# Experts' weights made ready in two pieces of 1024 columns a pair of images, in place of four of 512

## The diff under test

Each matrix is made in two pieces of 1024 columns, in rounds 6/7 and 13/14, with one load buffer of 1024 columns in place of two of 512 and halves of 1024 columns. The loads are issued in rounds 0 and 8, the stores in rounds 8 and 15. `store_halves` and `low_half` are called by `rounds` of SyncE and VectorE.

```diff
--- before.py
+++ after.py
@@ -40,7 +40,7 @@
 TILES_IN_BURST = {}
 TILES_AT = [()] * 5 + [(0,), (1, 2), (3,), (4, 5), (6, 7), (8, 9), (10, 11), (12, 13), (14, 15)] + [()] * 2
 FIRST_TILES = {2: (0, 1), 3: (2, 3), 4: (4, 5, 6), 5: (7, 8, 9), 6: (10, 11, 12), 7: (13, 14, 15)}
-LOAD_AT, HIGH_AT, LOW_AT, STORE_AT = (0, 4, 8, 11), (6, 9, 11, 13), (7, 10, 12, 14), (8, 10, 12, 15)
+LOAD_AT, HIGH_AT, LOW_AT, STORE_AT = (0, 8), (6, 13), (7, 14), (8, 15)
 RESULT_AT = {6: 0, 7: 1, 8: 2, 9: 3, 11: 4, 12: 5, 13: 6, 15: 7}
 STACK = 3 * HD
 SLOTS = 2 * P
@@ -57,7 +57,7 @@
 NH = 2 * NTOP
 GROUPS = 464
 FILL_ROWS = GROUPS // 4
-WCH = 512
+WCH = 1024
 GSTEPS, PSTEPS = 31, 4
 WSCALE = 64.0
 WN = CT * FF
@@ -175,7 +175,7 @@
         ODD = sb("ODD", [P, HW], U32)
         EPS = sb("EPS", [P, 2])
         FILL = sb("FILL", [P, C])
-        WC = [sb(f"WC{i}", [P, WCH]) for i in range(2)]
+        WC = sb("WC", [P, WCH])
         WCH_H, WCH_L = sb("WCH_H", [P, WCH], F16), sb("WCH_L", [P, WCH], F16)
         ONE = sb("ONE", [2, NT], F16)
         GW = sb("GW", [P, CT, NE])
@@ -251,7 +251,7 @@
         logits, counted, gstep, astep, pstep = sem("logits"), sem("counted"), sem("gstep"), sem("astep"), sem("pstep")
         x_out, sent, gated, nought_set = sem("x_out"), sem("sent"), sem("gated"), sem("nought_set")
         sw_in, sw_scaled, sw_hi, sw_lo = sem("sw_in"), sem("sw_scaled"), sem("sw_hi"), sem("sw_lo")
-        wc_in, wc_hi, wc_lo, wc_out = [sem(f"wc_in{i}") for i in range(2)], sem("wc_hi"), sem("wc_lo"), sem("wc_out")
+        wc_in, wc_hi, wc_lo, wc_out = sem("wc_in"), sem("wc_hi"), sem("wc_lo"), sem("wc_out")
         logits_out, counts_out = sem("logits_out"), sem("counts_out")
         small_set, stats_ready = sem("small_set"), sem("stats_ready")
 
@@ -444,15 +444,15 @@
                     store_halves(j, u, STORE_AT.index(s))
                 if s in LOAD_AT:
                     k = LOAD_AT.index(s)
-                    if not (isinstance(j, int) and 2 * j + u == 0 and k < 2):
-                        sp.wait_ge(wc_lo, count(8 * j + 4 * u + k - 1))
-                    sp.dma_start(WC[k % 2][:], (w1, w2)[u][part(j)].rearrange("o p k f -> p (o k f)")[:, part(k, WCH)]
-                                 ).then_inc(wc_in[k % 2], 16)
+                    if not (isinstance(j, int) and 2 * j + u == 0 and k < 1):
+                        sp.wait_ge(wc_lo, count(4 * j + 2 * u + k))
+                    sp.dma_start(WC[:], (w1, w2)[u][part(j)].rearrange("o p k f -> p (o k f)")[:, part(k, WCH)]
+                                 ).then_inc(wc_in, 16)
                 if s == CENTRE_AT + 1:
-                    store_halves(j, u, 3)
+                    store_halves(j, u, 1)
 
             def store_halves(j, u, k):
-                sp.wait_ge(wc_lo, count(8 * j + 4 * u + k + 1))
+                sp.wait_ge(wc_lo, count(4 * j + 2 * u + k + 1))
                 for h, v in enumerate((WCH_H, WCH_L)):
                     sp.dma_start(ws_d[part(j), u, h].rearrange("o p n -> p (o n)")[:, part(k, WCH)], v[:]).then_inc(wc_out, 16)
 
@@ -465,7 +465,7 @@
 
             schedule(sp, front, rounds, lambda s, j, u: None, centre, lambda i, j, u: None, post, shared_weights,
                      lambda i, c: None, lambda f, c: None, results)
-            sp.wait_ge(wc_out, PAIRS * 8 * 16)
+            sp.wait_ge(wc_out, PAIRS * 4 * 16)
             sp.wait_ge(fill_out, 6 * 16)
             sp.wait_ge(y_out, PAIRS * 2 * 16)
             sp.wait_ge(x_out, PAIRS * 16)
@@ -703,9 +703,9 @@
                     inverse(a, (s - 6) // 4)
                 if s in HIGH_AT:
                     k = HIGH_AT.index(s)
-                    act.wait_ge(wc_in[k % 2], 16 * (2 * a + k // 2 + 1))
-                    wait(act, wc_out, 32 * (4 * a + k))
-                    nc.scalar.mul(WCH_H[:], WC[k % 2][:], WSCALE).then_inc(wc_hi, 1)
+                    act.wait_ge(wc_in, 16 * (2 * a + k + 1))
+                    wait(act, wc_out, 32 * (2 * a + k))
+                    nc.scalar.mul(WCH_H[:], WC[:], WSCALE).then_inc(wc_hi, 1)
 
             def tail(i, j, u):
                 if i == 0:
@@ -935,11 +935,11 @@
                 if s % 4 == 3 and s > 4:
                     quarter(a, s // 4 - 1)
                 if s in LOW_AT:
-                    low_half(4 * a + LOW_AT.index(s), LOW_AT.index(s))
+                    low_half(2 * a + LOW_AT.index(s), LOW_AT.index(s))
 
             def low_half(n, k):
                 dve.wait_ge(wc_hi, n + 1)
-                nc.vector.scalar_tensor_tensor(out=WCH_L[:], in0=WC[k % 2][:], scalar=WSCALE, in1=WCH_H[:],
+                nc.vector.scalar_tensor_tensor(out=WCH_L[:], in0=WC[:], scalar=WSCALE, in1=WCH_H[:],
                                                op0=ALU.mult, op1=ALU.subtract).then_inc(wc_lo, 1)
 
             def tail(i, j, u):
```

## The computation

```python
    x = _L0_conv_ref(x, L0_conv_wfilt, L0_conv_conv_w, L0_conv_conv_b, 8)
    t = _to_tokens(x)
    t = t + _L1_attn_ref(_ln_t(t), L1_attn_w_qkv, ..., L1_attn_b_proj)
    t = t + _L1_ffn_ref(_ln_t(t), L1_ffn_gate_w, L1_ffn_w1, L1_ffn_b1, L1_ffn_w2, L1_ffn_b2, L1_ffn_sw1, ...)

    def _ffn(x, w1, b1, w2, b2):
        h = jax.nn.gelu(x @ w1.T + b1, approximate=False)
        return h @ w2.T + b2
    ...
    for e in range(E):
        we = jnp.sum(jnp.where(topk_idx == e, topk_w, 0.0), axis=-1)
        out = out + we[:, None] * _ffn(xt, w1[e], b1[e], w2[e], b2[e])
```

## Where the time went without the edit

| | before |
|---|---|
| median of 3 runs | 2009.99 us (1998.98 to 2013.8) |
| profiled execution, its time / its span | 2012.78 us / 2010.7 us |
| PE (TensorE matmul) busy | 1755.7 us (87%) |
| DVE (VectorE) busy | 1252.8 us (62%) |
| ACT (ScalarE) busy | 897.3 us (45%) |
| POOL (GpSimd) busy | 866.2 us (43%) |
| granted TensorE clock, mean | 0.938 |
| `WC` loads | x64, 256.0 KB each, 4.2 us to landing |
| `ws_d` stores | x128, 128.0 KB each, 1.9 and 2.0 us to landing |

### One profiled run, no edit

The page is one execution under the profiler, slowest core; times in us unless marked ns, Lnnn a source line. Parts: engine busy times, 40 slices in busy tenths (PEclk is TensorE's granted clock), DMA queues, the critical chain, the costliest instruction groups (busy, mean ns, idle before and its releaser), DMA issues. The chain is left out here.

```text
span 2010.7 us, 44734 instructions
## 1 busy us (share of the span) xinstructions
PE 1755.7 (87%) x14152; PEld 1211.4 (60%) x14152; DVE 1252.8 (62%) x3082; ACT 897.3 (45%) x1526; POOL 866.2 (43%) x995
## 2 busy tenths in 40 slices
PE   4666789989989889989889888886999999999997
PEld 2333345555555455555455455565899999998996
DVE  1344667767757757767767756554566666666664
ACT  1233445545545545544544544533344444444443
POOL 1220242542542532542542552452555555555554
PEclk8777889999989989999999998888999999999999
DMA  3303332341441341442332342108422222222322
GB/s 115 81 32 81 87 72 75 85 104 54 89 104 46 85 91 59 91 91 59 91 81 68 72 89 60 49 23 330 103 49 47 50 47 50 50 44 50 47 50 39
DMA packets 126159, 150.12 MB, mean 75 GB/s; under 512 B 18974, under 2 KB 105170, under 8 KB 125648
## 3 DMA queue, kind: packets, MB, share of 16 engines
q1 hardware_dynamic: 99952, 117.34, 22.8%
q0 software_dynamic: 25792, 29.87, 9.1%
q10 hardware_dynamic: 288, 1.22, 0.2%
HBM read 90.63 MB, written 58.19 MB: 74 GB/s over the span
## 5 line engine op out<-in xcount | busy, mean ns | idle before, releaser
L700 ACT ACTIVATE PR<-SC 98x784 f32<-98x784 f32 x256 | 211.1, 825 | 343.7 <-PE SC L1154 343.0
L1361 ACT ACTIVATE H<-hp,B1E 128x256 f32<-128x256 f32 x448 | 212.3, 474 | 338.2 <-PE hp L1498 337.7
L904 DVE TENSOR_REDUCE MX<-SC 98x4 f32<-98x784 f32 x256 | 249.0, 973 | 153.2 <-PE SC L1154 152.9
L1498 PE MATMUL hp<-XT,W1H 128*128 128x256 f16 x1792 | 299.0, 274 | 1.9 <-SPq L1346 1.9
L1498 PE MATMUL hp<-XT,W1L 128*128 128x256 f16 x896 | 245.4, 274 | 0.0
L1508 PE MATMUL yp<-W2H,HH 128*128 x896 | 245.3, 274 | 0.0
L1508 PE MATMUL yp<-W2L,HH 128*128 x896 | 245.3, 274 | 0.0
L1508 PE MATMUL yp<-W2H,HL 128*128 x896 | 245.2, 274 | 0.0
L1397 DVE TENSOR_TENSOR HL<-H,HH 128x256 f16<-128x256 f32 x448 | 191.3, 427 | 15.5
L1458 POOL DMA_INDIRECT out<-Y,DEST x112 | 181.5, 1620 | 31.6 <-issue 17.1
L1498 PEld LDWEIGHTS hp<-XT,W1H 128*128 x1792 | 176.1, 98 | 23.2 <-issue 2.1
(11 more groups left out here) (185 smaller groups left out, 3658.3 us busy)
## 6 DMA issues: line engine op xcount, KB each, us to landing
WC<-in_w SPq DMA_DIRECT2D x64, 256.0 KB, 4.2
FL<-in_filt SPq DMA_DIRECT2D x16, 588.0 KB, 7.8
QS<-split_d SPq DMA_DIRECT2D x96, 98.0 KB
KS<-split_d SPq DMA_DIRECT2D x96, 98.0 KB
ws_d<-WCH_H SPq DMA_DIRECT2D x64, 128.0 KB, 1.9
ws_d<-WCH_L SPq DMA_DIRECT2D x64, 128.0 KB, 2.0
X<-in_x SPq DMA_DIRECT2D x16, 392.0 KB, 6.6
split_d<-HI SPq DMA_DIRECT2D x16, 392.0 KB, 3.1
```

The lines of the kernel that those rows point to most:

```text
L700: nc.scalar.activation(PR[s % 3].rearrange("p h i n -> p h (i n)"), SC[0][0:TT, :, 0:NT], ACT.Exp, scale=HD ** -0.5).then_inc(ex_done, 1)
L904: nc.vector.tensor_reduce(MX[:, 0:2, 2 * pp:2 * pp + 2, combo], SC[1][0:TT, :, 0:NT].rearrange("p h (i n) -> p h i n", i=2), AX.X, ALU.max ...
L1361: nc.scalar.activation(H[f % 4][:], hp[f % 4][:, 0:SLOTS], ACT.Gelu, bias=bias[:, f:f + 1], scale=1.0 / WSCALE).then_inc(gelu_done, 1)
L1498: mm = nc.tensor.matmul(hp[f % 4][:, 0:SLOTS], w[:, at], XT[:, x, :], start=(k == 0 and w is w1h and x == k), stop=(k == CT - 1 and w is w1l))
```

## Forecast, written ahead of the run

TensorE was taken as the busiest engine, so time other engines hold it up counts. From 2010 us, 12 x (1.6 + 1.4) = 36 us removed and 6 us added gave 1980 us, range 1965 to 2000.

## On the chip

Run time went down by 1.1%.

| | before | after |
|---|---|---|
| median of 4 runs | 2011.64 us (1998.98 to 2013.8) | 1984.73 us (1979.57 to 1992.73) |
| ratio, 95% interval | | 0.9889 (0.9862 to 0.9916) |
| profiled execution, span | 2010.7 us | 1982.6 us |
| PE busy | 1755.7 us | 1750.9 us |
| granted TensorE clock, mean | 0.938 | 0.936 |

The change makes the kernel 1.1% faster, about 22 us by the ratio (17 to 28 us), 28 us between the two profiled executions.

What follows compares the result with a forecast made beforehand.

Steps and rivals of the forecast that it cites:

- The main cause: Attention stage: ScalarE's piece waits for the previous piece's store, 36.0 us in 14 waits, delaying K's evacuations and TensorE.
- The size of the pause: TensorE standing still until QSQ, K's last evacuation write: 1.6 us on the mean in 12 pairs, to be removed.
- The slow matmuls behind the pause: Eight TensorE matmuls after the pause run at half clock, 3.33 us against 1.97; 1.4 us in each of 12 pairs removed.
- The wider pieces: ScalarE's at most 0.6 us more in round 6, absorbed by idle; VectorE's ahead of XC charged 0.4 us a pair, 6 us.
- the clock's term: The slow matmuls behind TensorE's pause, granted clock at half: 1.4 us in each of 12 pairs, to be removed.
- the time given back in round 10: Part of VectorE's 6 us charge returns where a piece falls away; no size given.
- The loads and the single buffer: The single buffer's loads have five rounds or more to land before use; no cost charged.
- The strongest way to the other side: Round 0's 512 KB load among Q and K reads, VectorE's 0.7 us in 16 pairs, no pause gained: 2035 us; over 1% slower 0.06.

## Afterwards

### Why the prediction was right, and where one term was wrong

The forecast was 1980 us (1965 to 2000) from 2010 us, and faster by over 1%; measured were 1984.73 us, with a ratio of 0.9889.

**The main cause: a wait of ScalarE for a store, in front of the evacuation of K.** Right. In the kernel before, the third of four pieces had to wait for the stores of the second (36.0 us in 14 waits for a store, all but 0.16 us of it this piece's), and the evacuation that TensorE needs next stood behind it in ScalarE's queue. The change put no piece there. TensorE's pause ahead of the value projection (F<-WV,XC) fell from 21.5 to 2.1 us. That this wait and not the number of pieces is the cause was shown both ways. With the four narrow pieces kept and a second pair of halves in place of the wait, the kernel took 1981.16 us (ratio to before 0.9864). With the two wide pieces kept and the second moved to just behind the first one's store, it took 2037.26 us (1.0139), with 31.9 us of pause. The wait cost what it had above a slack: in all 12 pairs of the kernel before, ScalarE's wait plus its piece of 0.63 us is 1.73 or 1.74 us more than TensorE's pause. As an estimate from these rows, a wait below about 1.1 us would have cost TensorE nothing.

**The size of the pause: 1.6 us in 12 pairs.** Right: 19 us forecast from the waits, 19.4 us gone.

**The slow matmuls behind the pause: 1.4 us in each of 12 pairs, 17 us.** This is the term that was mis-sized. The forecast took it from one pair, where the eight matmuls took 3.33 us at a mean granted clock of 0.57 (between the levels of 1.2 and 2.4 GHz, 0.5 and 1.00 of full speed); the same eight took 1.97 us later, and 1.97 us at 1.00 behind the pause of the pair at 862.40 us. The timeline of all pairs shows the slow stretch in 4 of the 12. There the next group of eight starts 5.97 to 6.19 us behind the first, and 4.58 us in the others, so 4 x 1.5 = 6 us. The waits' row had told how often the pause comes; nothing had told how often the clock falls behind it. With two wide pieces and the wait put back TensorE paused longer, 2.28 to 2.98 us, and the slow stretch followed in 11 of 12 pairs. The length alone doesn't decide it: in the kernel before it followed pauses of 1.49, 1.55, 1.86 and 2.31 us and not one of 2.15 us. What else does is open.

**The wider pieces: no cost on ScalarE, 0.4 us a pair on VectorE, 6 us.** Right in kind, a little low ahead of XC. ScalarE's piece took 1.04 us in place of 0.62 us and ended before its next input was there. VectorE's took 1.22 in place of 0.69 us, and TensorE's wait for XC, the normalised input that VectorE writes a few instructions behind the piece, rose from 0.59 to 1.13 us in the pair looked at, from 10.1 to 18.7 us in all (about 6.5 us of it in the 12 steady pairs, the rest in earlier ones). In round 10, where a piece fell away, 0.28 us a pair came back: TensorE's wait of 0.20 us for the maxima there is gone. Net 0.26 us a pair.

The doubling costs less than double: VectorE's instruction took 0.682 us at 512 columns and 1.219 us at 1024 (medians), so the part that its width doesn't change is 2 x 0.682 - 1.219 = 0.145 us. The Trainium skill (VectorE: DVE Perf Modes, the section on the TRN2 errata for SBUF-source operations) gives (N+151)/0.96 ns for an f32 `tensor_tensor` add, 691 ns at 512 columns and, as an estimate from that formula, 1224 ns at 1024. The trace agrees within about 1%, with 682 and 1219 ns for this kernel's operation, a `scalar_tensor_tensor` with an f16 result.

**The sum with the measured terms.** Pause 19.4, slow matmuls 6, back in round 10 12 x 0.28 = 3.4, wait for XC 12 x 0.54 = 6.5 the other way: 22.3 us. The ratio says 22 us (17 to 28). The two profiled executions differ by 28.1 us, 26.5 of them in the pairs. What is left over, about 4 us, comes from several sides. From the first maxima to the last, TensorE's idle time fell by 23.8 us and its busy time by 3.2 us. Of the idle time, TensorE's wait for the shared expert's hidden values (HS) gave 4.6 us and that for the loaded halves of K (KS) 3.3 us that are not in the sum, and the wait for XC in the early pairs took about 2 us back. Of the busy time, 6 us were won behind the pause, so about 3 us were lost in matmuls elsewhere that ran slower. Whether the change brought these is not shown: in the kernel with four narrow pieces and a second pair of halves, which was as fast, the waits for HS and KS did not fall (17.4 and 18.3 us, against 15.8 and 16.6 before), and the executions of one kernel differ by more than 4 us (1979.57 to 1992.73 after). The mean granted clock is 0.938 before and 0.936 after. Of the 8 us between the forecast gain of 30 us and this sum, the clock's term explains 11 us, and the time given back in round 10, which had no figure of its own, 3 us the other way.

**The loads and the single buffer.** Right: in the changed kernel no idle time ahead of a piece is put down to a load. A load of 512 KB landed in 5.3 us at the median, 4.2 us before for 256 KB, and five rounds or more lie between the issue of a load and its use.

**The strongest way to the other side** was 2035 us: the wide load in the way of the reads of Q and K, and a new wait right behind the one taken away. Of its 25 us only 11 us were priced (0.7 us on VectorE in 16 pairs); the rest, for the load, came from no row. Neither came. TensorE's wait for KS was 16.6 us before and 13.3 us after, and ahead of F<-WV,XC 2.1 us of waiting are left.

### What to carry to other kernels

Side work is cheap where its engine is idle, but it must not wait there for longer than what stands behind it has slack (here about 1.7 us for the wait and the piece together): look at what that is, and give the side work its own buffer, or a round in which what it waits for has long landed. The gain here came from one place out of four, and both cures, fewer pieces or a second pair of halves, gave it. A slow stretch seen behind a pause in one pair is counted over all pairs before it is multiplied.

### What the runs showed that I had not expected

- A pause of 1.23 to 2.31 us of TensorE was followed by slow matmuls in 4 of 12 pairs (eight of them in 3.33 to 3.58 us in place of 1.97), one of 2.28 to 2.98 us, in the kernel with two wide pieces and the wait put back, in 11 of 12 (2.51 to 3.73 us).
- Twice the bytes did not take twice the time: two stores of 256 KB landed 2.0 and 2.8 us after issue, two of 128 KB 1.9 and 2.0 us. The Trainium skill (DMA: Bandwidth & Descriptors, Anatomy of one DMA) has a fixed part of about 2.0 us for a DMA issued from GpSimd and puts most of it on the confirmation that the last byte has landed; the stores of 128 KB here, issued from SyncE, took about that in all (1.9 and 2.0 us). In the pair looked at, the second store was issued at 629.38 and ScalarE went on at 631.54, so 2.16 us of its wait of 2.59 us were the landing of that store. Whether smaller pieces would have shortened it was not run.
- With the first low half (1.22 us of VectorE) moved from round 7 to round 10, nothing was gained that can be measured: TensorE's wait for XC fell by 15.2 us, that for the score maxima rose by 9.4 us, smaller waits took most of the rest, and the time stayed at 1985 us.
